# A fused attention and feed-forward layer on one core: the product with ones moved behind the projection's half, and the prologue's first-pass scores in four PSUM slots

## What was changed

Two places in the attention stage change.

First, the prologue. `scores_max(j)` for `j` below 12 goes through four slots (banks 0 to 7) instead of two (banks 0 to 3), and units 12 to 15 go back to the two slots. A unit below 14 waits for the slot's user four units before it, where it waited for the one two units before. For block 0, `high_shift` moves from behind `sum_exp(10)` to right behind the logarithm, and `turn_shift` from behind `row_max(12)` to behind `row_max(9)`.

Second, at step 4 of blocks 5 to 63 the projection's half stands ahead of the product with ones instead of behind it. Nothing is computed otherwise.

```diff
             def unit(j):
-                return j // TPB, j % TPB // QUAD, j % QUAD, bank_s1 + 2 * (j % 2)
+                slot = j % 4 if j < LEAD - 4 else j % 2
+                return j // TPB, j % TPB // QUAD, j % QUAD, bank_s1 + 2 * slot
+
+            def before(j):
+                return j - 4 if j < LEAD - 2 else j - 2
...
-                    if j >= 2:
-                        if summed(j - 2):
-                            pe.wait_ge(b_exp1, sums(j - 2))
+                    if before(j) >= 0:
+                        if summed(before(j)):
+                            pe.wait_ge(b_exp1, sums(before(j)))
                         else:
-                            pe.wait_ge(b_max, j - 1)
+                            pe.wait_ge(b_max, before(j) + 1)
...
+                    if kt in at_out and pb > QUAD:
+                        odd_slot(n)
+                        project(pb, at_out.index(kt))
                     if kt == at_sum and pb > 0:
                         odd_slot(n)
                         sum_keys(pb - 1)
-                    if kt in at_out and pb > QUAD:
-                        odd_slot(n)
-                        project(pb, at_out.index(kt))
                     context(n)
...
                     if j == TPB:
                         log_sum(0)
-                    if j == TPB + 2:
                         high_shift(0)
...
                     row_max(j)
-                    if j == TPB + 4:
+                    if j == TPB + 1:
                         turn_shift(0)
```

## The computation

```python
xn = layernorm(x)
qkv = xn @ W_attn                       # 16 query heads and 4 key heads of 16, 4 value heads of 64
q, k = rope(q), rope(k)
scores = einsum('bkgqd,bkld->bkgql', q, k) / 4.0
ctx = einsum('bkgql,bkle->bkgqe', softmax(scores), v)
x = x + ctx @ W_out + b_out
# then a feed-forward part with a router over 6 small experts, on layernorm(x)
```

## Where the time went without the edit

| | us |
|---|---|
| median of three runs | 1250.31 (1247.42 to 1252.75) |
| the profiled execution, its time | 1250.61 |
| the profiled execution, its span | 1248.7 |
| PE busy in the span | 1183.5 (95%) |
| ACT busy | 1002.5 (80%) |
| DVE busy | 852.8 (68%) |
| POOL busy | 819.0 (66%) |

### Its profile

The page is one execution under the profiler, slowest core; times in us unless marked ns, Lnnn a source line. Parts: engine busy times, 40 slices in busy tenths (PEclk is TensorE's granted clock), DMA queues, the critical chain, the costliest instruction groups (busy, mean ns, idle before and its releaser), DMA issues. The chain is left out here.

```text
span 1248.7 us, 20206 instructions
## 1 busy us (share of the span) xinstructions
PE 1183.5 (95%) x5824; PEld 490.6 (39%) x5824; DVE 852.8 (68%) x1347; ACT 1002.5 (80%) x2099; POOL 819.0 (66%) x905
## 2 busy tenths in 40 slices
PE   6885688999999999999999999999999999999897
PEld 5653222333333333333333333333333333333565
DVE  5666655777777777777777777777777777773486
ACT  4544577999999999999999999999998999998342
POOL 5553388777777777777777777777777767778320
PEclk9997689999999999999999999999999999999998
DMA  5658111111111111111111112111111111200011
GB/s 166 200 161 236 52 27 48 49 49 49 49 49 49 49 49 48 49 48 47 47 47 48 47 46 48 48 49 49 49 49 49 49 49 49 49 3 2 17 60 60
DMA packets 64727, 74.53 MB, mean 60 GB/s; under 512 B 25729, under 2 KB 39794, under 8 KB 64626
## 3 DMA queue, kind: packets, MB, share of 16 engines
q1 hardware_dynamic: 64066, 72.54, 21.3%
q10 hardware_dynamic: 560, 0.79, 0.2%
HBM read 53.36 MB, written 19.92 MB: 59 GB/s over the span
## 5 line engine op out<-in xcount | busy, mean ns | idle before, releaser
L1047 DVE TENSOR_REDUCE negm<-ps 128x1 f32<-128x1024 f32 x512 | 625.8, 1223 | 273.1 <-PE ps L839 273.1
L1008 ACT ACTIVATE probs<-ps 128x512 f32<-128x512 f32 x1024 | 557.4, 599 | 102.0 <-PE ps L854 90.3
L763 POOL TENSOR_TENSOR key_sums<-key_sums,probs 128x512 f32<-128x512 f32 x384 | 491.1, 1279 | 215.0 <-ACT probs L1008 205.1
L868 PE MATMUL ps<-probs,vg 128*64 128x512 f32 x2048 | 556.1, 621 | 1.0 <-ACT probs L1008 0.8
L958 ACT ACTIVATE ps<-ps,negm 128x1024 f32<-128x1024 f32 x256 | 278.7, 1089 | 19.4 <-DVE negm L1047 19.4
L839 PE MATMUL ps<-k,q 48*128 48x512 f32 x1024 | 259.1, 506 | 24.1 <-ACT ps L958 18.4
L839 PEld LDWEIGHTS ps<-k,q 48*128 48x128 f32 x1024 | 97.1, 188 | 435.0 <-issue 301.6
L854 PE MATMUL ps<-q,k 50*128 50x512 f32 x1024 | 208.4, 403 | 7.9 <-DMA q<-shift_rows 6.0
L868 PEld LDWEIGHTS ps<-probs,vg 128*64 128x64 f32 x2048 | 102.2, 135 | 160.7 <-ACT probs L1008 95.1
L760 POOL TENSOR_TENSOR key_sums<-probs 128x512 f32<-128x512 f32 x64 | 81.8, 1278 | 57.0 <-ACT probs L1008 57.0
L854 PEld LDWEIGHTS ps<-q,k 50*128 50x128 f32 x1024 | 97.8, 187 | 27.2 <-ACT probs L1008 14.9
(11 more groups left out here) (86 smaller groups left out, 885.5 us busy)
## 6 DMA issues: line engine op xcount, KB each, us to landing
q<-qk_parts SPq DMA_DIRECT2D x384, 64.0 KB, 2.6
qk_parts<-parts_t SPq DMA_DIRECT2D x16, 512.0 KB, 4.0
k<-qk_parts SPq DMA_DIRECT2D x64, 128.0 KB
vg<-v_rows SPq DMA_DIRECT2D x32, 256.0 KB, 8.2
xs<-in_L_attn_x_dram SPq DMA_DIRECT2D x8, 512.0 KB, 5.4
v_rows<-v_out SPq DMA_DIRECT2D x8, 512.0 KB, 5.4
k<-qk_parts SPq DMA_DIRECT2D x64, 64.0 KB
q<-shift_rows SPq DMA_DIRECT2D x256, 2.0 KB
```

The lines of the kernel that those rows point to most:

```text
L763: nc.gpsimd.tensor_tensor(total, total, new, ALU.add).then_inc(b_sum, 1)
L868: mm = nc.tensor.matmul(ps[h * DV:(h + 1) * DV, bank_ctx, :], vg[pb // 2 % KRING][:, kt, :], probs[:, n % RING, h, :], start=(kt == 0), st ...
L1008: nc.scalar.activation(probs[:, n % RING, h, :], ps[:, bank_scores(n, h), :], ACT.Exp).then_inc(b_exp2, 1)
L1047: nc.vector.tensor_reduce(negm[:, pb % 4, j % TPB:j % TPB + 1], ps[:, bank:bank + 2, :], AX.XY, ALU.max, negate=True).then_inc(b_max, 1)
```

## On the chip

The kernel now needs 1.1% less time.

| | before | after |
|---|---|---|
| median (range) of four runs each, us | 1249.21 (1247.42 to 1252.75) | 1236.51 (1233.97 to 1237.0) |
| ratio after / before, 95% interval | | 0.9891 (0.9864 to 0.9918) |
| the profiled execution, its time | 1250.61 | 1236.41 |
| the profiled execution, its span | 1248.7 | 1234.5 |
| PE busy in the span | 1183.5 (95%) | 1177.6 (95%) |

The change makes the kernel 1.1% faster, 12.7 us by the medians. The forecast was 1235.

What follows compares the result with a forecast made beforehand. TensorE's sequence was taken to bound the steady stage, waits the prologue. From 1250.6 us, 8.3 for the prologue and 7.1 for the reordered blocks gave 1235.2, said as 1235; range 1229 to 1243.5.

Steps and rivals of the forecast that it cites:

- The steady stage: Blocks 5 to 63, reordered step 4: 0.12 us less per block, 59 blocks, 7.1 us gained.
- S: Start of the product with ones in a steady block, from which the forecast counted TensorE's and ScalarE's later steps.
- 0.03 us that I charged for ScalarE: Steady blocks: next projection at S + 7.16 by ScalarE, S + 7.13 by TensorE alone; taken off the 0.15 us gain.
- row-group rule: Step 4: context's weight load would wait for the product with ones, losing 0.23 us per block; 1255.9 us, chance 0.02.
- The prologue: Start of attention stage: four slots make VectorE's maxima the bound; first second-pass exponential at about 134.6, 6.7 us earlier.
- signs of being wrong: Listed trace signs, among them a first second-pass product still released by the DMA and new half-clock stretches after 165 us.
- The product of 140.51 is then possible at 132.2, before it is wanted. The cover is 2 us.: Prologue's end: shift write lands at about 128.3, so the read-back would not hold up the first second-pass product.
- From there everything is 8.3 us earlier.: After block 1's shift stall: all later work moves with block 0's read-back, 8.3 us earlier.
- 5.5 us as the bound: Lower bound of the prologue's gain, if the write of block 0's shifts is held up by 3 us more.
- The rival with the clock: Denser prologue brings full clock early, some 3 us more gained: 1232 or 1230 us, chance 0.08.
- the stall: TensorE's wait for block 1's shifts at 158.83, forecast to shrink from 2.8 to 1.2 us.
- The sum: Whole kernel: 1250.6 - 8.3 - 7.1 = 1235.2, said as 1235; 1231 to 1239 with chance 0.60.

Runs made afterwards that it cites:

- a1: The kernel after, unchanged, timed and traced a second time: 1236.49 us, ratio 0.9891 to the kernel before.
- e2: The kernel before with only the new order at step 4 (projection ahead of the product with ones): 1240.52 us, ratio 0.9933.
- e5: The kernel after with the product with ones one place further back, behind the context's products: 1286.65 us, ratio 1.0298.
- e3: The kernel after with four slots, but block 0's `high_shift` and `turn_shift` in their old places: 1236.92 us, ratio 0.9903.
- e9: The kernel before with only GpSimd's bias additions spread, one at step 1 of blocks 1 to 16: 1241.12 us, ratio 0.9933.
- e1: The kernel after with the old order at step 4, so only the prologue is new: 1240.53 us, ratio 0.9933.
- e7: The kernel after with block 1's shift write moved ahead of the queued keys, values and queries of block 4 on SyncE: 1235.77 us, ratio 0.9889.
- e8: The kernel after with bias additions spread, block 1's shift ahead of the fetches, and block 0's transposition one maximum later: 1225.14 us, ratio 0.9810.
- e4: The kernel after with block 0's transposition behind the maximum of unit 10 instead of unit 9: 1233.79 us, ratio 0.9881.
- e10: The kernel after with bias additions spread and block 0's transposition one maximum later, SyncE's order unchanged: 1228.58 us, ratio 0.9825.
- e6: The kernel after with GpSimd's output-bias additions spread, one at step 1 of blocks 1 to 16: 1225.64 us, ratio 0.9814.

## Afterwards

### Why the prediction was right, and where it wasn't

**The steady stage, as forecast and for the reason given.** 0.90 us from the projection to the product with ones, 0.48 from there to the context, and the logarithm, exponentials and next projection at S + 0.69, 6.04 and 7.15 (forecast 0.70, 6.06 and 7.16). 7.5 us were gained against 7.1 in the profiled execution of after, and 6.3 in a1 and e2, where part of the blocks take 15.70 us. The reason shown by e2 and e5: the order on TensorE pays as long as the sums reach ScalarE before its chain sets the block. The 0.03 us that I charged for ScalarE was about right: from the context to the next projection it is 613.48 - 606.81 = 6.67 us, 0.02 more than the 6.70 - 0.05 that TensorE alone would take. In block 4 the logarithm came late because ScalarE had exponentials to do first, as in the steady stage of before (601.77), and the earlier trace rows were the right ones to take it from.

On the row-group rule (the Trainium skill, "TensorE: Matmul & The Clock Gate", section "The mechanism") the trace decided against it; the same section also names a background weight buffer into which a load may go, which I had passed over. TensorE's weight loads of the kernel after, behind the product of 606.33 that runs to 606.98:

```profile
606.60 0.36 PEld L875 LDWEIGHTS ps<-probs,vg 128*64 128x64 f32 x4
```

The load of the context starts before that product's end, all rows used by both. That end is modelled, but the start times aren't: the context's product comes 0.48 us behind the product with ones, and the rule as I read it gave 0.86.

**The prologue: the right mechanism, the relay and maxima nearly to the figure.** Counted from the stage's start: VectorE's ten maxima took 11.41 us (11.75 forecast), its wait 1.09 (1.2), the transposition came at 13.33 (13.7), the first exponentials at 21.77 (22.04). Of my signs of being wrong two came all the same: the first second-pass product was still released by the DMA, and there was a stretch at half clock after 165 us, at 1146.6, that before did not have.

**The step that failed: "The product of 140.51 is then possible at 132.2, before it is wanted. The cover is 2 us."** I let the write land 1.7 us after its issue, and it took 3.36 in the profiled execution of after and 2.61 in a1. Windows from write to read-back, after and then e3:

```profile
126.78:130.14 3.36, 0.00 (x0) 0.00 (x0) 3.36 (x4) 1.25 (x3) 0.00 (x0) 0.50 0.13 43
```

```profile
127.70:129.25 1.55, 0.47 (x2) 0.47 (x4) 1.02 (x1) 1.03 (x2) 0.00 (x0) 0.50 0.07 11
```

In the four traces with the old relay (before, e2, e3, e9) it takes 1.53 to 1.55 us, all with a DMA share of 0.07 and 11 GB/s. In the nine with the early one it takes 2.16 to 3.36 us, with 0.13 or 0.14 and 41 to 44 GB/s. So other transfers beside it lengthen it, but the share doesn't say by how much. The Trainium skill, "DMA: Bandwidth & Descriptors", section "Queues, rings and completion order", has it that a transfer's semaphore is counted up only after every earlier write of that DMA engine; longer waits beside other transfers are in line with that, though no trace shows the order of writes by itself.

So the 2 us of cover were gone: TensorE was released by the DMA in all 13 traces (after 1.52 us of idling in the one of after, 0.77 in a1, 0.41 in e1). At that place it costs little in the kernel after, 0.4 us at most (21.77 against 21.40 in a1 and e1, where the first exponentials came right behind ScalarE's own work), because ScalarE is busy with unit 14 until 133.45 + 1.09 = 134.54 anyway.

**The step that was mis-sized by it: "From there everything is 8.3 us earlier."** It was 7.0 in the profiled execution of after. The 8.3 were the gain of the read-back, and they hang on the same landing. Counted from the stage's start, the read-back came at 130.14 - 113.15 = 16.99 us instead of 24.01, which is 7.0 earlier; by my figures it would have been 128.3 - 112.56 = 15.74. Block 1's product then came at 39.20 instead of 46.27, 7.07 earlier. In a1, the same kernel, the write landed sooner (read-back at 16.25) and that product came at 38.04, 8.2 earlier: near the forecast. The before side moves as well, to 45.81 in e2. So one pair of traces can't size this term better than by a microsecond. The mechanism holds over all the traces: that product follows the read-back of block 0 by 21.2 to 22.6 us in each of the kernels with SyncE's old order, whatever the prologue, and by 20.19 and 19.53 in e7 and e8, where the order is another. I had 5.5 us as the bound for a write held up by 3 us more; it was held up by 0.9 to 1.7 in the two traces of after.

**The rival with the clock.** Windows behind the first exponentials of the second pass, before and after:

```profile
141.30:146.40 5.10, 4.84 (x14) 1.37 (x14) 2.17 (x2) 3.92 (x9) 1.63 (x3) 0.50 0.44 131
```

```profile
134.90:143.00 8.10, 8.10 (x22) 2.35 (x24) 3.36 (x3) 4.96 (x11) 2.90 (x4) 0.50 0.59 139
```

TensorE was at half clock for 5.1 us of dense work before and for 8.1 us after. Full speed came earlier, at 143.0 instead of 146.4, but later relative to the work. So this rival didn't pay. TensorE reached the stall 5.7 us earlier (43.46 to 37.80, the product's start less the wait) and not 6.7, and the stall, 1.40 us, covered that. That the stall came near its forecast of 1.2 us is in part luck: both the arrival and the landing were late.

Where neither kernel has a stretch at half clock between the stall and ones (1), the gain at ones (1) is 54.92 - 47.64 = 7.3 us (e2 against a1) to 7.9 (against e1).

**The sum.** 7.0 to 7.9 us of prologue with stall, and 6.3 to 7.5 of blocks (7.2 or 8.4 less the 0.9; the two periods are told in the last section), make 13.3 to 15.4; the last stretch takes 1.2 back where it falls to half clock. 12.7 us by the medians and 13.6 by the ratio fit 12.1 to 15.4. The forecast's 1235 was 1.5 us too low. Stretches at half clock, which the sum had nowhere, cost the kernel before 1.5 us in one place and the kernel after 1.2 in another (in the profiled executions); that they nearly cancel is luck.

**What stays open.** Why TensorE falls to half clock behind some of its waits of 1.2 us or more and not behind others, why the changed order has two periods, and whether e4's and e7's edits help.

### What to carry to other kernels

Where an instruction stands in its engine's list can change how long its neighbours take (here 0.15 us a block when the products with ones stand next to the context's), and moving it down costs only when its result then reaches the next engine after that one's slack is gone: work out both chains from one start time, as S + so much, and compare. When a stall is removed, look at which engine is nearly full in just that stretch: here GpSimd, with 47 of 51.5 us, was worth nearly as much as the whole change (10.9 us against 12.7), and the average over the span (66%) hid it. A small transfer that a queue's later entries hang on moves all of them with its landing: cost that landing from the traffic at its new place.

### What the runs showed of the hardware that I had not expected

- One and the same small write takes 1.5 us to its read-back with little else on the DMA engines (share 0.07), 2.2 to 3.4 us in nine traces with a share of 0.13 or 0.14 (2.16 in e10, 3.36 in after), and 4.83 us behind the queries, keys and values in after (1.52 in e7, ahead of them).
- The changed order has two periods. In the profiled executions of after, e4 and e6 all the steady blocks but the last few take 15.66 or 15.67 us; in those of a1, e2, e3, e7, e8 and e10 some take 15.70 or 15.71. The kernel before has 15.79 in nearly all. The same kernel shows both (a1 is after), and it is 1.2 us from ones (5) to the last. TensorE in a1:

```profile
607.23 0.65 PE L890 MATMUL ps<-key_sums,ones 128*64 128x256 f32 x4
...
622.89 0.65 PE L890 MATMUL ps<-key_sums,ones 128*64 128x256 f32 x4
...
638.60 0.65 PE L890 MATMUL ps<-key_sums,ones 128*64 128x256 f32 x4
```

- Stretches of 3.4 or 6.8 us at half clock come with TensorE busy all through them, each shortly behind a wait of 1.2 us or more, and not in the same places from one execution to the next. In a1 there are three between ones (1) and (5), at 175.4, 192.4 and 209.5 us, 2.1, 1.4 and 0.7 us behind waits of 1.21, 1.40 and 1.44 us; the first:

```profile
175.40:178.80 3.40, 3.40 (x10) 1.09 (x12) 1.22 (x1) 2.22 (x5) 3.26 (x4) 0.50 0.04 5
```

Ones (1) to (5) took 70.41 us there, 2.7 more than in the other execution of the same kernel. Two traces of one kernel so differ by more than many an edit is worth, and a stretch should be compared with the clock's row beside it.
